# Results of routed-expert tiles scattered to token rows, with the address carried in the row

## What was changed

Rows of `expert_rows` become 129 wide: 128 features and, in the last column, the number 4 x token + choice as an integer. VectorE stages each tile of tokens in one of two buffers `STAGED` (four copies of the row and the four numbers, step V), and GpSimd scatters from there, each of the four scatters now a step of its own. Rows that no token fills get numbers past the last token, written by the stores that clear `expert_rows`. VectorE copies the column of numbers out of each loaded tile (step T1), and GpSimd scatters the tile's result by them to a new array `expert_out` (T4), which is in the order of tokens. Step A becomes one plain transfer of 1 MB for a chunk, issued by SyncE. `XG` holds 5 loaded tiles instead of 6, and steps U, V and A have new lags and spreads in `order()`. `WB` and `YN` now lie in the staging buffers.

```diff
-XGS, YTS = 6, 4
+XGS, YTS, IDS = 5, 4, 8
+WIDE = DIM + 1
+SPARE = TOKENS * CHOSEN
...
-           "L": 2, ... "H": 16}
-    pool = {"S": 11 if step[1] < 2 else 22, "VG": 7, "U": 16, "A": 16}
+           "L": 2, ... "H": 16, "V": 5}
+    pool = {"S": 11 if step[1] < 2 else 22, "VG": 7, "U": 5}
...
                 for n in range(KT):
-                    add(("U", 1, b, n), (("I", 1, b, PARTS["I"] - 1), 6), *([(("U", 1, b, n - 1), 0)] if n else []))
+                    behind = ("U", 1, b, n - 2, CHOSEN - 1) if n >= 2 else ("U", 1, b - 1, KT + n - 2, CHOSEN - 1)
+                    add(("V", 1, b, n), (("I", 1, b, PARTS["I"] - 1), 6), *([(behind, 12)] if b or n >= 2 else []))
+                    for k in range(CHOSEN):
+                        former = ("U", 1, b, n, k - 1) if k else ("U", 1, b, n - 1, CHOSEN - 1)
+                        add(("U", 1, b, n, k), (("V", 1, b, n), 6), *([(former, 0)] if n or k else []))
...
-                for q in range(CT):
-                    former = ("A", 1, c, q - 1) if q else ("A", 1, c - 1, CT - 1)
-                    add(("A", 1, c, q), (("T4", SHARE_AT[SHARE_OF[c // 2] + 1] - 1), 12), ...)
-                add(("Y2", m, c, 0), (("Y1", m, c), 8), (("A", 1, c, CT - 1), 50), ...)
+                add(("A", 1, c), (("T4", SHARE_AT[SHARE_OF[c // 2] + 1] - 1), 24), (("Y2", 1, c - 2, 0), 24) if c >= 2 else (("Y1", 1, c), 0))
+                add(("Y2", m, c, 0), (("Y1", m, c), 8), (("A", 1, c), 24), ...)
...
                     if j >= XGS:
-                        sp.wait_ge(x_turned, j - XGS + 1)
...
+                        sp.wait_ge(id_copied, j - XGS + 1)
...
-                if kind == "T4":
-                    j, (p, n) = step[1], share(step[1])
-                    sp.wait_ge(yt_copied, j + 1)
-                    sp.dma_start(XS[p][bass.ds(rows_of.pop(j), P), :], YT[j % YTS]).then_inc(ys_out[j % YTS], 16)
+                if kind == "A":
+                    c = step[2]
+                    if c >= 2:
+                        sp.wait_ge(combined, c - 1)
+                    for k in range(YTS):
+                        sp.wait_ge(ys_out[k], 16 * len(range(k, SHARE_AT[SHARE_OF[c // 2] + 1], YTS)))
+                    rows = YK[c * CHUNK * CHOSEN:(c + 1) * CHUNK * CHOSEN, :]
+                    sp.dma_start(GA[c % 2], rows.rearrange("(t p k) m -> p t k m", t=CT, p=P)).then_inc(gathered[c], 16)
...
+            def scatter(b, n, k):
+
+                if n == 0 and k == 0:
+                    pool.wait_ge(index_set, b + 1)
+                if k == 0:
+                    pool.wait_ge(staged, b * KT + n + 1)
+                pool.indirect_dma_start(XS[SHARE_OF[b]][:, :], bass.IndirectOffsetOnAxis(IDX[:, b * KT + n, k:k + 1], 0),
+                                        STAGED[n % 2][:, k, :], None).then_inc(scattered[n % 2], 16)
...
-                if kind == "A":
-                    gather(step[2], step[3])
+                if kind == "T4":
+                    j = step[1]
+                    pool.wait_ge(yt_copied, j + 1)
+                    pool.indirect_dma_start(YK[:, :], bass.IndirectOffsetOnAxis(IDT[:, j % IDS:j % IDS + 1], 0), YT[j % YTS], None)\
+                        .then_inc(ys_out[j % YTS], 16)
...
+                if kind == "V":
+                    _, _, b, n = step
+                    v.wait_ge(index_set, b + 1)
+                    if b or n >= 2:
+                        v.wait_ge(scattered[n % 2], 16 * CHOSEN * ((b * KT + n) // 2))
+                    t, row = b * KT + n, STAGED[n % 2]
+                    v.tensor_copy(row[:, :, 0:DIM], XN3[:, t:t + 1, :].broadcast_to([P, CHOSEN, DIM]))
+                    v.tensor_copy(row[:, :, DIM:WIDE].bitcast(I32), w["homes"][:, t, :].unsqueeze(2)).then_inc(staged, 1)
+                if kind == "T1":
+                    j = step[1]
+                    v.wait_ge(x_turned, j + 1)
+                    if j >= IDS:
+                        v.wait_ge(ys_out[j % YTS], 16 * ((j - IDS) // YTS + 1))
+                    v.tensor_copy(IDT[:, j % IDS:j % IDS + 1], XG[j % XGS][:, DIM:WIDE].bitcast(I32)).then_inc(id_copied, 1)
...
-                        v.wait_ge(gathered[c], 16 * CT * CHOSEN)
+                        v.wait_ge(gathered[c], 16)
+                        if c == 0:
+                            for k in range(2):
+                                v.wait_ge(scattered[k], 16 * CHOSEN * KT // 2 * BATCHES)
```

More of the change, by code:

```diff
@@ L197, in spread_of @@
     dve = {"N": 7, "P1": 4, "P2": 4, "P3": 4, "P4": 4, "F": 5, "D": 6, "E": 4, "W": 4, "Q": 5, "R": 5, "Y2": 5, "Y3": 5,
-           "L": 2, "G": 5, "B": 4, "T": 4, "Y1": 4, "I": 8, "J": 5, "K": 3, "H": 16}
-    pool = {"S": 11 if step[1] < 2 else 22, "VG": 7, "U": 16, "A": 16}
+           "L": 2, "G": 5, "B": 4, "T": 4, "Y1": 4, "I": 8, "J": 5, "K": 3, "H": 16, "V": 5}
+    pool = {"S": 11 if step[1] < 2 else 22, "VG": 7, "U": 5}
     if kind == "Y2" and step[1] == 1 and step[3] == 0:
@@ L305, in order @@
                 add(("Y1", m, c), (("Y0", m, c), 6))
-                for q in range(CT):
-                    former = ("A", 1, c, q - 1) if q else ("A", 1, c - 1, CT - 1)
-                    add(("A", 1, c, q), (("T4", SHARE_AT[SHARE_OF[c // 2] + 1] - 1), 12), *([(former, 0)] if c or q else []),
-                        *([(("Y2", 1, c - 2, 0), 0)] if c >= 2 else []))
-                add(("Y2", m, c, 0), (("Y1", m, c), 8), (("A", 1, c, CT - 1), 50), *([(("Y2", m, c - 1, 5), 0)] if c else []))
+                add(("A", 1, c), (("T4", SHARE_AT[SHARE_OF[c // 2] + 1] - 1), 24), (("Y2", 1, c - 2, 0), 24) if c >= 2 else (("Y1", 1, c), 0))
+                add(("Y2", m, c, 0), (("Y1", m, c), 8), (("A", 1, c), 24), *([(("Y2", m, c - 1, 5), 0)] if c else []))
             parts("Y2", m, c)
@@ L387, in order @@
                 t0, t1 = SHARE_AT[n:n + 2]
-                until([(("Y0", 1, c1 - 1), 0), (("K", 1, SHARES[n][-1]), 8)] + [(("U", 1, b, KT - 1), 16) for b in SHARES[n]])
+                until([(("Y0", 1, c1 - 1), 0), (("K", 1, SHARES[n][-1]), 8)] + [(("U", 1, b, KT - 1, CHOSEN - 1), 16) for b in SHARES[n]])
                 for j in range(t0, t0 + XGS):
@@ L443, in build_program @@
         KF = [t[:, :, :].rearrange("p a b -> p (a b)").bitcast(FP32) for t in KG]
-        XG = [KF[0][:, k * P:(k + 1) * P] for k in range(XGS)]
-        XTT = [KF[0][:, (XGS + k) * P:(XGS + k + 1) * P] for k in range(2)]
+        XG = [KF[0][:, k * WIDE:(k + 1) * WIDE] for k in range(XGS)]
+        XTT = [KF[0][:, XGS * WIDE + k * P:XGS * WIDE + (k + 1) * P] for k in range(2)]
         HT = [KF[1][0:HALF, 2 * k * P:2 * (k + 1) * P] for k in range(2)]
@@ L460, in build_program @@
         Y = sb("Y", [P, CT, DIM])
-        YN = sb("YN", [P, CT, DIM])
+        STAGED = [sb(f"STAGED{k}", [P, CHOSEN, WIDE]) for k in range(2)]
+        WB, YN = [t[:, :, :].rearrange("p k m -> p (k m)")[:, 0:CHUNK].rearrange("p (t m) -> p t m", t=CT) for t in STAGED]
         OT = sb("OT", [P, CHUNK])
-        WB = sb("WB", [P, CT, DIM])
         WARM = sb("WARM", [1, 1])
@@ L499, in build_program @@
         IDX = sb("IDX", [P, TILES, CHOSEN], I32)
+        IDT = sb("IDT", [P, IDS], I32)
         WK = sb("WK", [P, TILES, CHOSEN])
@@ L509, in build_program @@
             "blk4": ([P, 32], BF16), "blk8": ([P, 32], BF16), "later": ([P, E1], FP32),
-            "tri": ([P, P], FP32), "ones": ([P, P], FP32), "eids": ([P, E1], FP32), "tids": ([P, 1], FP32),
+            "tri": ([P, P], FP32), "ones": ([P, P], FP32), "eids": ([P, E1], FP32), "tids": ([P, 1], FP32), "homes": ([P, TILES, CHOSEN], I32), "blank": ([P, 2, ZERO_ROWS // P], I32),
             "wqk0": ([P, P], FP32), "wv0": ([P, 64], FP32), "wo0": ([P, P], FP32), "bo0": ([P, P], FP32),
@@ L525, in build_program @@
               for a, L in enumerate(LAYERS)]
-        XS = [nc.dram_tensor(f"expert_rows{p}", [n, DIM], FP32, kind="Internal").ap() for p, n in enumerate(SHARE_ROWS)]
+        XS = [nc.dram_tensor(f"expert_rows{p}", [n, WIDE], FP32, kind="Internal").ap() for p, n in enumerate(SHARE_ROWS)]
+        YK = nc.dram_tensor("expert_out", [SPARE + sum(SHARE_ROWS), DIM], FP32, kind="Internal").ap()
         x_in = [sem(f"x_in{c}") for c in range(CHUNKS)]
@@ L533, in build_program @@
         zeros_set, zeroed = sem("zeros_set"), sem("zeroed")
+        staged, id_copied = sem("rows_staged"), sem("homes_copied")
         prefix_set, index_set, tile_rows_set, table_set = [sem(n) for n in ("prefix_set", "index_set", "tile_rows_set", "table_set")]
-        scattered = [sem(f"scattered{b}") for b in range(BATCHES)]
+        scattered = [sem(f"scattered{k}") for k in range(2)]
         xg_in = [sem(f"xg_in{k}") for k in range(XGS)]
@@ L615, in _ @@
         def _(sp):
-            rows_of = {}
             x_v = t_in["x"].rearrange("(t p) c -> p t c", p=P)
@@ L682, in _ @@
                         sp.wait_ge(scored, len(TB.exps))
-                        for b in SHARES[p]:
-                            sp.wait_ge(scattered[b], 16 * KT * CHOSEN)
```

(47 more changed lines are left out.)

## What the kernel has to compute

```python
def _L1_ffn_ref(hidden_states, gate_w, gate_bias, gate_proj, up_proj, down_proj, ...):
    x = hidden_states.reshape(-1, H)                 # 4096 x 128
    topk_idx, topk_w = _gate(x, gate_w, gate_bias)   # 4 of 16 experts for each token
    combine_w = (one_hot(topk_idx, E) * topk_w[..., None]).sum(1)
    g = einsum('th,eih->tei', x, gate_proj)          # I = 176
    u = einsum('th,eih->tei', x, up_proj)
    y = einsum('tei,ehi,te->th', silu(g) * u, down_proj, combine_w)
    y = y + silu(x @ shared_gate_w.T) * (x @ shared_up_w.T) @ shared_down_w.T
    return y
...
x = x + _layernorm(_L1_ffn_ref(_layernorm(x), ...))
```

## Baseline

| what | before |
|---|---|
| time, median of 3 (lowest to highest) | 2121.98 us (2119.25 to 2125.95) |
| the profiled execution: time, span | 2126.62 us, 2124.9 us |
| busy: PE, ACT, DVE, POOL | 1764.1, 1486.4, 906.3, 568.7 us |
| 128 indirect scatters of input rows (L771), 977 ns each | 125.1 us busy |
| 64 of the 128 indirect gathers (L783, into `PR`), 982 ns each | 62.8 us busy |
| plain 1 MB store of zeros, issue to landing | 5.7 us |
| output store of 256 KB, issue to landing | 2.4 us |

### Its profile

The page is one execution under the profiler, slowest core; times in us unless marked ns, Lnnn a source line. Parts: engine busy times, 40 slices in busy tenths (PEclk is TensorE's granted clock), DMA queues, the critical chain, the costliest instruction groups (busy, mean ns, idle before and its releaser), DMA issues.

```text
span 2124.9 us, 34523 instructions
## 1 busy us (share of the span) xinstructions
PE 1764.1 (83%) x11590; PEld 650.8 (31%) x11590; DVE 906.3 (43%) x3060; ACT 1486.4 (70%) x1735; POOL 568.7 (27%) x683
## 2 busy tenths in 40 slices
PE   4888898888988888888999996987787789968950
PEld 1222222221222122122443442232222356545620
DVE  4244434222202020111677775466474574366445
ACT  3998999999999999998454446987786144423410
POOL 2231312112100000000014233434636164272065
PEclk9999999999999999999999997999898799988985
DMA  4443444444311011010013123323241133232211
GB/s 112 160 155 117 152 157 136 154 147 132 120 31 31 24 31 27 27 31 2 0 40 119 45 71 109 106 86 101 75 158 38 40 107 111 70 109 82 80 54 52
DMA packets 145236, 180.69 MB, mean 85 GB/s; under 512 B 18971, under 2 KB 118683, under 8 KB 139163
## 3 DMA queue, kind: packets, MB, share of 16 engines
q1 hardware_dynamic: 130771, 116.93, 19.0%
q0 software_dynamic: 14240, 60.84, 8.0%
HBM read 79.27 MB, written 98.44 MB: 84 GB/s over the span
## 4 chain that ended last, share of the span: by engine, by line
PE 40%; ACT 23%; issue 14%; DVE 12%; POOL 8%; DMA 1%; SPq 0%; DVEq 0%; POOLq 0%; ACTq 0%
ACT PR L828 22%; PE PS L1022 10%; PE PS L1088 5%; PE PS L1066 5%; PE PS L1002 4%; PE PS L1036 4%; POOL PR L783 3%; PE PS L1105 3%; POOL expert_rows L771 2%; POOL WT L783 2%; PE PS L942 2%; PE PS L1153 2%; PE PS L1095 1%; POOL PR L761 1%; DVE PR L1671 1%
## 5 line engine op out<-in xcount | busy, mean ns | idle before, releaser
L828 ACT ACTIVATE PR<-PS 128x1536 f32<-128x1536 f32 (+1 forms) x972 | 1196.0, 1401 | 110.6 <-PE PS L1002 109.7
L1022 PE MATMUL PS<-PR,VG 128*32 128x512 f32 (+3 forms) x5632 | 720.5, 591 | 51.9 <-POOL PR L761 37.5
L1002 PE MATMUL PS<-QG,KG 32*128 32x512 bf16 (+4 forms) x2816 | 376.4, 377 | 124.8 <-ACT PR L828 105.2
L1002 PEld LDWEIGHTS PS<-QG,KG 32*128 32x128 bf16 (+1 forms) x2816 | 94.8, 92 | 669.9 <-ACT PR L828 542.2
L1320 DVE COPY OSB<-PS 128x512 f32<-128x512 f32 x32 | 22.1, 691 | 447.4 <-PE PS L1022 447.3
L1022 PEld LDWEIGHTS PS<-PR,VG 128*32 128x32 f32 x5632 | 118.5, 109 | 241.0 <-issue 189.8
L717 POOL MEMSET VG<- 128x1024 f32 x37 | 35.2, 951 | 514.5 <-PE PS L1022 514.5
L1066 PE MATMUL PS<-PR,MW 128*128 128x512 f32 x304 | 157.7, 602 | 14.7 <-DVE PR L1671 14.7
L895 ACT ACTIVATE PR<-PS,b 128x512 f32<-128x512 f32 x128 | 87.5, 686 | 115.5 <-PE PS L1036 115.5
L1088 PE MATMUL PS<-MW,KG 128*128 x316 | 139.7, 525 | 12.8 <-DVE KG L1656 4.1
L742 POOL TENSOR_TENSOR SQ<-QKF 128x512 bf16<-128x512 f32 (+1 forms) x22 | 29.8, 1353 | 446.4 <-issue 216.3
(11 more groups left out here) (213 smaller groups left out, 1855.6 us busy)
## 6 DMA issues: line engine op xcount, KB each, us to landing
expert_rows<-WT POOLq DMA_DIRECT2D x42, 1024.0 KB, 5.7
KG<-k_rows SPq DMA_DIRECT2D x64, 256.0 KB, 3.2
KG<-k_rows SPq DMA_DIRECT2D x32, 512.0 KB, 3.8
KG<-expert_rows SPq DMA_DIRECT2D x158, 64.0 KB
expert_rows<-KG SPq DMA_DIRECT2D x158, 64.0 KB
QG<-q_rows SPq DMA_DIRECT2D x64, 128.0 KB, 3.5
QG<-q_rows SPq DMA_DIRECT2D x32, 256.0 KB, 4.6
q_rows<-PT SPq DMA_DIRECT2D x16, 192.0 KB, 2.9
```

Of the source, the lines that this page charges most:

```text
L828: act.activation(PR[:, at:at + n, :], PS[:, bank:bank + n, :], ACT.Exp, scale=LAYERS[a].scale).then_inc(exped, 1)
L1002: last = pe.matmul(PS[:, slot(e) + n, col:col + CHUNK - off], KG[k][r0:r0 + rows, h // L.hps, kt * P:(kt + 1) * P], QG[k][r0:r0 + rows, h ...
L1022: last = pe.matmul(PS[32 * h:32 * h + 32, ACC, off:CHUNK], VG[:, v, kt, h, :], PR[:, (TB.at[u] + h) % RINGS[a], col:col + CHUNK - off], st ...
```

## Expected

It took GpSimd to become the limit of the first tile run and VectorE to bound the tail. Terms -35 -20 +45 -4, put at about -14 to -20 us, gave 2104 us, range 2074 to 2136.

## On the chip

Run time went up by 0.58%.

The changed kernel takes 2135.74 us (median, 2131.72 to 2137.99) beside 2122.99 us of the kernel before, a ratio of 1.0058 with a 95% interval of 1.0043 to 1.0074: it is slower by about 0.6%. The profiled execution has a span of 2134.7 us beside 2124.9.

A forecast was written before the change was run, and what follows sets the result against it.

The forecast's parts named there:

- The tail: After the last tile's store: 64 gathers leave the path, VectorE's chunk sums bound it, 10 us for last scatter and first transfer; -35 us.
- Share 0's run: First run of 79 tiles: 79 + 64 GpSimd scatters at 1.28 us, 183 us, exceed a stretch of about 150 us; +45 us.
- The middle: From 1800 to 2000 us: VectorE waits for gathers and holds up TensorE, idle 31 us instead of 10; -20 us.
- Attention: In attention, finer interleaving may return some 4 us; counted as -4 us.
- The strongest way to slower: First run of tiles: GpSimd's backlog stops VectorE's staging copies too, 75 us lost, about 2134 us; slower overall given 0.20.

## Looking back

### Why the prediction was wrong

The forecast was 2104 us and faster; the kernel became slower, to 2135.74 us. That lies just inside the upper end of the range given, 2136, but by luck: that end was priced from a loss of 75 us in share 0's run, which did not come. Two costs made it slower. The larger one was forecast: GpSimd, which now also scatters the results, became the limit of share 0's run (the 79 tiles of batches 0 and 1), and this run became 46.1 us longer; with share 0's results stored plainly the kernel took 2096.33 us. What turned the gain into a loss is the second cost, which was not forecast. In the list of steps, three of VectorE's chunk sums (each adds up the expert results of 512 tokens) came to stand ahead of the loads of share 1's first tiles, and TensorE was idle for about 36 us. With these sums moved behind the first tile the kernel took 2116.38 us, a little less than the 2123.16 us that the kernel before took in the same series (ratio 0.9973, 0.9962 to 0.9985).

Step by step:

- *The tail, from share 1's last result to the end, forecast at -35 us: the gathers leave it, and VectorE's sums set its length.* It became 33.2 us shorter, from 99.8 to 66.6 us. That step held: no GpSimd work is left on the chain of waits there, and VectorE's four sums set the end, 11.8 us apart where nothing else stands between them. One part had another cause: 10 us were put down for the last scatter and the first transfer, but the first sum starts 14.4 us after the last result, and before it the chain holds TensorE's work for the shared experts.
- *Share 0's run, forecast at +45 us: GpSimd becomes its limit.* It became 46.1 us longer, from 139.4 to 185.5 us. The mechanism held: as long as scatters of input rows and of results alternated, GpSimd did one every 1.26 us and hardly waited. Without the 79 result scatters the run took 147.2 us. That the size came out so close is in part luck. The forecast took 143 operations one after another; but 6 of the 64 input scatters were done before the run, and for the last 25 of the 79 tiles GpSimd was no longer the limit and waited for ScalarE, 16.0 us in all.
- *The middle, forecast at -20 us: VectorE waits for gathers and so holds up TensorE, and the idle time goes with the gathers. This step failed.* The gap between the two runs and share 1's run together grew by 8.2 us, from 183.3 to 191.5. Two things were wrong. First, most of the idle time before was VectorE's own work, four sums of 11 us each between the tiles: TensorE waited 22.4 us for VectorE there, and VectorE only 3.8 us for a gather ahead of its sums. With no gathers and the sums back between the tiles, share 1's run took 156.6 us beside 166.4 before, so 9.8 us was gained there, with the added copies of the number column in it. Second, the step took it that the sums stay where they were in the list. With the new lags, three of them come ahead of share 1's first load in the list, and SyncE, which issues in that order, held the loads until VectorE was through: the gap went from 16.9 to 51.4 us, and share 1's run, now nearly free of sums, from 166.4 to 140.1.
- *Attention, forecast at -4 us: finer interleaving returns a little.* The direction held, the size did not: attention ended 32.1 us sooner, and 11.3 us of that were left at the first tile. With only one part of the change put into the kernel before, each input scatter a step of its own in the list, attention ended 37.3 us sooner and the kernel took 2097.63 us (a single time). In the changed kernel TensorE then waited 16.9 us for VectorE's counts of the routing, and 5.5 us in that run; why is not shown.

The four terms as measured are -33.2, +46.1, +8.2 and -11.3, together +9.8 us, which is the difference of the two spans. With the middle at its forecast of -20 us, the same sum would be -18.

The strongest way to slower that was named, a backlog of GpSimd that stops VectorE too, did occur: VectorE waited 40.6 us for landed scatters in share 0's run. But that run lost 46 us and not the 75 it was priced at; what the forecast lacked was the change of order in the list.

### What to carry to other kernels

Before work is moved onto an engine, count its operations stretch by stretch: over the whole program GpSimd was busy for only 29% of the span, yet for one stretch of 130 us it had no time left. The stage became 46 us longer, and 38 of these went when GpSimd no longer had the results to scatter. When lags in a list are changed, look at what now stands ahead of the next stage's loads on every engine that works through the list in order, the one that issues transfers above all. And before idle time is put down to a wait, check in the trace whether the engine waited for was itself waiting, or working.

### What the runs showed of the hardware that was not expected

GpSimd's time for an indirect scatter of 128 rows hardly depended on what was scattered: 977 ns mean for input rows of 512 bytes from one place, 987 ns for rows of 516 bytes from the staging buffers, 980 ns for the results, each with about 0.3 us behind it. These times are those of the issue: an input scatter landed 2.3 us after its issue began (median, in share 0's run). The Trainium skill (Perfetto Trace Analysis, DMA Instruction — SWDGE (GPSIMD)) says of such transfers that the reported end is the last descriptor and not the data; the two times measured here agree.

Rows of 129 words instead of 128 cost little: an input scatter landed 2.4 us after its issue began (median of all 128), where it was 2.2 before, and its source buffer had changed too. The clearing stores of 1032 KB landed after 4.7 us (median), those of 1024 KB before after 5.7.

TensorE's granted clock stood at 0.56 on average in the 36 us between the two runs in which it was busy for 0.79 us, near the lower of its two levels (1.2 GHz). In share 1's run, where it was busy for 116.77 of 120 us, it was 1.00, the upper level (2.4 GHz). In the 130 us of share 0's run in which GpSimd was full it was 0.87; in such a stretch before it was 1.00.
